# Attention output divided after the product with V instead of before it, in an eight-core fused layer, with the weight-sum loads and one variance moved

## The chip, the cores and the metric

One Trainium2 chip; the program runs on 8 cores (two dies of four) at once, every core on its own 1024 tokens. The metric is the device time of the slowest core in microseconds (us). Within a core five engines run their own instruction streams: TensorE (PE: matmuls, and PEld: its weight loads), VectorE (DVE), ScalarE (ACT), GpSimd (POOL) and SyncE (SP, which here only starts transfers; POOL starts transfers too). They meet through semaphores that the program writes out by hand.

## The reference

`x` is 4 x 2048 x 4096. Two residual blocks follow each other, each behind a layernorm without weights:

```python
q, k, v = x @ wq, x @ wk, x @ wv          # 32 query heads, 8 key/value heads of 128
q = q.reshape(b, 8, 4, s, 128).transpose(0, 2, 1, 3, 4)
scores = softmax(einsum('bghqd,bhdk->bhqk', q, k) / sqrt(128))   # the 4 query heads of a group add up
values = einsum('bhqk,bhkd->bhqd', scores, v)
attn = values.reshape(b, s, 1024) @ wo
...
base = x @ kernel + bias                                          # 4096 x 4096
delta = B_eff @ (A_eff @ x) + lora_B_shared @ (lora_A_shared @ x) # rank 32 each
x = x + attn(layernorm(x));  x = x + base(layernorm(x)) + delta(layernorm(x))
```

Because `scores` sums the four query heads before the softmax, the four slices of `wq` of a head are added first, and each core has 8 heads with 1024 queries against 2048 keys.

## The kernel before

A core computes K and V for the 2048 tokens of its sequence and Q for its own 1024. Everything is bf16 with fp32 sums. The program has four stages.

**Norms and first products.** The 2048 tokens come in, are centred, and the first K and V products run.

**Attention, 64 steps.** A step t is one head and 128 queries. PE does, in this order: the scores S(t) into `psS`, 4 matmuls of 512 columns (L1086); fill place 0; 8 transposes of the first half of P(t-1) into `psT` (L1097); fill place 1; 8 transposes of the second half (L1103); fill place 2; and the product with V for step t-1, 16 matmuls of 128 columns into `psO` (L1114). A fill is a part of a projection of a later head (table `FILL`, L939 for Q and K, L953 for V), 1.7 us of PE each, so that PE has work while the softmax of step t runs elsewhere. The softmax: DVE takes the row maxima (L712); ACT turns the first half of the transposed P out of `psT` (L858), then computes the exponential with its row sums (L863); DVE copies the second half of the transposed P (L717), takes the reciprocal of the sums (L721) and multiplies the whole of P by it (L723, 128 x 2048). ACT copies the product with V to `O_fm` (L870), which is laid out by head dimension x query as the next stage wants it. `psS` is single, so S(t+1) waits for the exponential of t; the transposes of step t-1 wait for the multiplied P; the product with V waits for the copy of `O_fm` before it.

DVE also has work that only has to be done sometime: sums of the rows of `wo` (`WSUM_AT`, L728, whose 16 parts come in by `wo_sum_in`, L397), the addition of the four `wq` slices of a head (`QADD_AT`, L748), and the gated sum of the LoRA matrices (`LORA_AT`, L757 and L760, whose parts `lst` SP loads two at a time). `lst` lies where the parts of `wo` lay (`wsb`), so SP waits for the last of the weight sums before its first load.

All projection weights come through a ring of five slots on POOL's queue; `slice_in` loads a slot as soon as its last user is done, `part_in` brings the further parts of `wq`. POOL runs its list in order: a load that waits holds those behind it.

**Output projection.** 66 items (`WO`): for each half c of 512 queries first a mean (`("m", c)`, L1046 and L1049), then 32 tiles of 8 matmuls (L1058). DVE adds the residual (L696) and subtracts the mean (L700), ACT squares (L843), and POOL adds the squares into `accq2` (L512 the first of a half, L515 the others). The first items stand in the fill places of the last steps (`WO_FILL`), the others behind the loop. `variance2(c)` (L1125) turns the 32 sums of a half into the variance; POOL cannot begin with the second half before `variance2(0)` has read the first.

**Last product.** 32 x 2 blocks of 32 matmuls (`ker_main`, L1141) with the 4096 x 4096 weights, which POOL loads into five buffers (`ker_in`, L504). The first three loads stand in POOL's list behind the 21st, 25th and 29th square of the second half (`n in (52, 56, 60)`), since the buffers are those of `wo`. LoRA products (L1155, L1144) go with them.

Of the kernel before, what the change touches and what calls it, by code (L numbers as in the profile page):

```python
# [112 lines left out]
for _t in range(57, 65):  # L113
    for _p in range(3):
        WO_FILL[(_t, _p)] = [_w]
        _w += 1
# [13 lines left out]
WSUM_AT = {6 + w * 23 // 15: w for w in range(16)}  # L130
# [8 lines left out]
def build_nc():  # L139
# [43 lines left out]
    stats = sb("stats", [128, 240], F32, 206.75)  # L183
# [14 lines left out]
    wo_sb = [sb(f"wo_sb{i}", [128, 4096], BF16, a) for i, a in enumerate(wo_at)]  # L198
    mB = sb("mB", [128, 1024], F32, 156)
# [18 lines left out]
    psTb = psT.bitcast(BF16)  # L218

# [3 lines left out]
    rC, sdc, mcol = stats[:, 0:16], stats[:, 16:18], stats[:, 224:232]  # L223
# [3 lines left out]
    wsp, wsum = stats[:, 80:208], stats[:, 208:216]  # L227
    wsh = stats[:, 216:220].bitcast(BF16)
    wsl = stats[:, 220:224].bitcast(BF16)
# [19 lines left out]
    with contextlib.ExitStack() as stx:  # L249
        def mk(nm):  # L250
            return stx.enter_context(nc.semaphore(nm))
# [18 lines left out]
        t_m, t_g, t_v, t_job, t_s, t_tr, t_o = (mk(n) for n in ("t_m", "t_g", "t_v", "t_job", "t_s", "t_tr", "t_o"))  # L270
        t_m2, t_wo, t_v2, t_ax, t_y = (mk(n) for n in ("t_m2", "t_wo", "t_v2", "t_ax", "t_y"))
# [94 lines left out]
        def run_gpsimd(e):  # L366
# [53 lines left out]
            slice_in(24)  # L420
            wo_sum_in(0)
            wo_sum_in(1)
# [6 lines left out]
            part_in(2, 0)  # L429
            part_in(2, 1)  # L430
            wo_sum_in(2)
            slice_in(28)
            wo_sum_in(3)
            part_in(2, 2)
            part_in(2, 3)
            wo_sum_in(4)
# [3 lines left out]
            wo_sum_in(5)  # L440
            part_in(2, 5)
            wo_sum_in(6)
            slice_in(29)
            part_in(3, 0)
            part_in(3, 1)
            wo_sum_in(7)
            slice_in(30)
            wo_sum_in(8)
            part_in(3, 2)
            wo_sum_in(9)  # L450
            part_in(3, 3)
            part_in(3, 4)
            slice_in(31)
            wo_sum_in(10)
            part_in(3, 5)
            wo_sum_in(11)
            part_in(4, 0)
            part_in(4, 1)
            wo_sum_in(12)
            wo_sum_in(13)  # L460
            part_in(4, 2)
            slice_in(34)
            part_in(4, 3)
            wo_sum_in(14)
            part_in(4, 4)
            wo_sum_in(15)
            part_in(4, 5)
            slice_in(32)
            slice_in(33)
            slice_in(35)  # L470
# [62 lines left out]
        def run_vector(e):  # L533
# [175 lines left out]
            for t in range(65):  # L709
# [8 lines left out]
                if t < 64:  # L718
                    e.wait_ge(a_e, t + 1)
                    r = rs[:, t % 2:t % 2 + 1]  # L720
                    mine(e.reciprocal(r, sexp[:, t % 2:t % 2 + 1]))  # L721
                    settle()
                    e.tensor_scalar(P_tm[t % 2][:, :], P_tm[t % 2][:, :], r, None, ALU.mult).then_inc(v_p, 1)  # L723
# [73 lines left out]
        def run_scalar(e):  # L797
# [88 lines left out]
        def run_tensor(e):  # L886
# [184 lines left out]

            for t in range(65):
# [33 lines left out]
                if t >= 1:  # L1106
                    if i >= 1:
                        e.wait_ge(a_o, i)
                    if qt == 0:
                        e.wait_ge(a_v, COPY_NO[JOB[("V", h // 2, 7, 1)]])  # L1110
                    for blk in range(16):
                        if blk == 8:
                            e.wait_ge(v_cp, i + 1)
                        ins = e.matmul(psO[:, 0:128], V_blk(blk, h * 128, (h + 1) * 128),  # L1114
                                       PT[blk // 8][:, (blk % 8) * 128:(blk % 8 + 1) * 128],
                                       start=(blk == 0), stop=(blk == 15))
                    ins.then_inc(t_o, 1)

# [8 lines left out]
            for w in range(N_WO_FILL, len(WO)):  # L1127
                wo_item(w)

# [28 lines left out]
            variance2(0)  # L1158
# [102 lines left out]
```

## Time and profile before

| what | us |
|---|---|
| three runs | 1725.41, 1564.13, 1665.61 (median 1665.61) |
| the profiled execution: its time, span of its slowest core | 1565.53, 1563.9 |
| spans of the eight cores | 1544.3 to 1563.9 |
| busy on the slowest core: PE, PEld, DVE, ACT, POOL | 1402.5, 841.6, 767.7, 288.4, 205.4 |

The trace is read on core 5, the slowest. The attention loop goes from 392.4 us (first scores) to 971.9 us, the output projection behind it to 1048.0, the last product from 1085.1 to the end. PE is busy for 90% of the span; in the 40 slices of the page every slice from the fourth on is at 0.6 or more, but for one that is at 0.2 (slice 28, 1056 to 1095 us), in which POOL is busy at 0.9. In the chain of work that ended last PE has 66%, transfers 13%, DVE 9%. A busy PE in the attention loop does not say that nothing waits there: the waits are short and many, and have to be read step by step.

### The profile page before, as it was taken

What the parts mean: (1) busy time and instruction counts of PE and PEld (TensorE: products, weight loads), DVE (VectorE), ACT (ScalarE), POOL (GpSimd) and SP (SyncE); (2) the same over time, 40 slices, a digit from 0 to 9 for tenths busy, and PEclk for the clock granted to TensorE, in tenths of its full rate; (3) what the DMA queues carried; (4) which work ended last, traced back from release to release, by engine and by line L of the source; (5) the groups of instructions that cost most, each with busy time, mean ns of one, the idle gap of its engine ahead of it and who ended that gap; (6) DMA issues with size and microseconds to landing.
All of it is one profiled execution on the core that took longest, in us unless ns stands there. A gap on an engine that the chain in (4) does not pass through costs nothing.

```text
span 1563.9 us, 24688 instructions; the slowest of 8 cores (1544.3 to 1563.9 us)
## 1 busy us (share of the span) xinstructions
PE 1402.5 (90%) x9528; PEld 841.6 (54%) x9528; DVE 767.7 (49%) x836; ACT 288.4 (18%) x407; POOL 205.4 (13%) x286
## 2 busy tenths in 40 slices
PE   2589999999799899999789689982999999999998
PEld 2378579886466477566545345431444444444444
DVE  4656535233467688677676669770312122122212
ACT  0000011110244344444333345103100000000000
POOL 0000101101001111010000025319100000000000
PEclk9689999999899999999989799995999999999999
DMA  8945947893959897886754966815866556655521
GB/s 206 241 119 134 218 81 170 121 215 48 167 83 155 138 147 117 157 175 143 170 139 98 187 203 197 293 14 66 173 155 130 121 130 138 128 121 131 128 61 41
DMA packets 73662, 221.33 MB, mean 142 GB/s; under 512 B 15888, under 2 KB 15888, under 8 KB 67344
## 3 DMA queue, kind: packets, MB, share of 16 engines
q0 software_dynamic: 35264, 117.98, 45.8%
q1 hardware_dynamic: 38288, 101.78, 20.0%
q8 instruction: 81, 1.33, 0.3%
q14 instruction: 29, 0.24, 0.1%
HBM read 312.01 MB, written 25.69 MB: 216 GB/s over the span
## 4 chain that ended last, share of the span: by engine, by line
PE 66%; DMA 13%; DVE 9%; issue 5%; ACT 3%; POOL 2%; DVEq 0%; SPq 0%; ACTq 0%; POOLq 0%
PE psS L1141 20%; PE psF L1141 9%; PE psF L939 8%; PE psF L953 6%; PE psS L939 5%; PE psS L953 4%; DVE stats L712 3%; PE psS L1058 3%; ACT P_tm L863 3%; PE psF L1058 2%; PE psS L1086 2%; DMA ring<-wq 2%; DMA ring<-wk 2%; DMA ring<-wv 2%; DMA lst<-lbt 2%
## 5 line engine op out<-in xcount | busy, mean ns | idle before, releaser
L939 PE MATMUL psF<-xc,ring 128*128 128x512 bf16 (+1 forms) x1184 | 266.6, 373 | 4.0 <-DVE xc L555 3.1
L1141 PE MATMUL psS<-xc,kbuf 128*128 128x512 bf16 x704 | 157.5, 382 | 37.1 <-DMA kbuf<-ker 37.1
L939 PEld LDWEIGHTS psF<-xc,ring 128*128 128x128 bf16 x1184 | 114.2, 100 | 116.3 <-issue 11.7
L789 DVE TENSOR_TENSOR psS<-psS,rB 128x512 f32<-128x512 f32 x44 | 30.7, 699 | 245.8 <-PE psS L1144 245.8
L712 DVE TENSOR_REDUCE stats<-psS 128x1 f32<-128x2048 f32 x64 | 146.1, 2283 | 5.7 <-PE psS L1086 5.5
L953 PE MATMUL psF<-ring,xc 128*128 128x256 bf16 x1184 | 140.9, 275 | 7.1 <-DMA ring<-wv 7.1
L863 ACT ACTIVATE P_tm<-psS,stats 128x2048 bf16<-128x2048 f32 x64 | 125.8, 1966 | 85.5 <-DVE stats L712 78.8
L1141 PEld LDWEIGHTS psS<-xc,kbuf 128*128 128x128 bf16 x704 | 69.3, 99 | 122.3 <-issue 40.9
L953 PEld LDWEIGHTS psF<-ring,xc 128*128 128x128 bf16 x1184 | 115.4, 99 | 25.3 <-issue 8.3
L939 PE MATMUL psS<-xc,ring 128*128 128x256 bf16 (+1 forms) x672 | 104.2, 320 | 23.7 <-DVE xc L555 12.1
L939 PEld LDWEIGHTS psS<-xc,ring 128*128 128x128 bf16 x672 | 69.8, 105 | 57.0 <-issue 28.1
L1141 PE MATMUL psS<-xc_1b,kbuf 128*128 128x512 bf16 x440 | 98.6, 379 | 0.0
L953 PE MATMUL psS<-ring,xc 128*128 128x256 bf16 x864 | 96.3, 273 | 0.0
L858 ACT ACTIVATE PT<-psT 128x1024 bf16<-128x1024 bf16 x64 | 65.5, 1024 | 162.6 <-PE psT L1097 162.6
L953 PEld LDWEIGHTS psS<-ring,xc 128*128 128x128 bf16 x864 | 84.4, 98 | 9.9
L515 POOL TENSOR_TENSOR accq<-accq,sq 128x512 f32<-128x512 f32 x62 | 83.9, 1353 | 35.7 <-ACT sq L843 28.6
L504 POOL DMA_DIRECT2D kbuf<-ker x64 | 33.9, 534 | 361.9 <-PE psS L1144 232.3
L1141 PEld LDWEIGHTS psS<-xc_1b,kbuf 128*128 128x128 bf16 x440 | 43.1, 98 | 51.9
L1141 PE MATMUL psF<-xc,kbuf 128*128 128x512 bf16 x320 | 70.7, 379 | 0.0
L1114 PE MATMUL psO<-PT,V_oth 128*128 128x128 bf16 x512 | 41.0, 226 | 32.7 <-DVE PT L717 32.4
L1058 PE MATMUL psF<-O_fm,wo_sb 128*128 128x512 bf16 x296 | 69.0, 380 | 0.2
L789 DVE TENSOR_TENSOR psF<-psF,rB 128x512 f32<-128x512 f32 x20 | 14.0, 699 | 111.4 <-PE psF L1144 111.4
(140 smaller groups left out, 1640.8 us busy)
## 6 DMA issues: line engine op xcount, KB each, us to landing
kbuf<-ker POOLq DMA_DIRECT2D x64, 512.0 KB, 7.8
stgA<-xln SPq DMA_DIRECT2D x24, 1024.0 KB, 15.1
qt<-wq POOLq DMA_DIRECT2D x42, 512.0 KB, 9.1
ring<-wk POOLq DMA_DIRECT2D x32, 512.0 KB, 13.0
ring<-wv POOLq DMA_DIRECT2D x32, 512.0 KB, 16.0
ring<-wq POOLq DMA_DIRECT2D x22, 512.0 KB, 10.9
wsb<-wo POOLq DMA_DIRECT2D x16, 512.0 KB, 7.2
lst<-lat SPq DMA_DIRECT2D x16, 512.0 KB, 7.9
```

What stands on the lines that cost most here:

```text
L504: e.dma_start(out=kbuf[o % 5][:, hf * 2048:(hf + 1) * 2048], in_=ker[o][:, hf * 2048:(hf + 1) * 2048]).then_inc(d_k[o % 5][hf], 16)
L515: ins = e.tensor_tensor(accq2[:, :], accq2[:, :], sq2[n % 2][:, :], ALU.add)
L712: e.tensor_reduce(nmx[:, t % 2:t % 2 + 1], psS[:, :], AX.X, ALU.max, negate=True).then_inc(v_mx, 1)
L789: mine(e.tensor_tensor(src, src, rB[:, c * 512:(c + 1) * 512], ALU.mult))
L858: e.activation(PT[0][:, :], psTb[:, :], AF.Copy).then_inc(a_cp, 1)
L863: e.activation(P_tm[t % 2][:, :], psS[:, :], AF.Exp, bias=nmx[:, t % 2:t % 2 + 1], accum_out=sexp[:, t % 2:t % 2 + 1]).then_inc(a_e, 1)
L939: ins = e.matmul(dst, ring[w][:, kc * 128:(kc + 1) * 128], x, start=(kc == 0), stop=(kc == 31))
L953: ins = e.matmul(bank(BANK[n])[:, 0:256], xc[:, LN_SLOT[unit], kc, (t % 2) * 128:(t % 2 + 1) * 128], ring[SLOT[s]][:, (kc % 16) * 256:(kc ...
L1058: ins = e.matmul(dst, wo_sb[ft // 4][:, (ft % 4) * 1024 + kc * 128:(ft % 4) * 1024 + (kc + 1) * 128], O_fm[kc][:, c * 512:(c + 1) * 512], ...
L1086: ins = e.matmul(psS[:, n * 512:(n + 1) * 512], Q_own[h % 2][:, qt * 128:(qt + 1) * 128], k, start=True, stop=True)
L1114: ins = e.matmul(psO[:, 0:128], V_blk(blk, h * 128, (h + 1) * 128), PT[blk // 8][:, (blk % 8) * 128:(blk % 8 + 1) * 128], start=(blk == 0) ...
L1141: e.matmul(bank(n % 6), kbuf[o % 5][:, kc * 128:(kc + 1) * 128], xc2(c, kc), start=(kc == 0), stop=False)
```

## The change

Six edits; the shortened diff follows them.

- P is no longer multiplied. DVE's reciprocal alone now releases step t (`v_p`), and the transposes wait for the exponential instead.
- The product with V swaps its operands: the transposed P is the stationary operand and V the moving one, so the result lies by query x head dimension. ACT multiplies it by the reciprocal in its copy to `On` (`o_scale`), one transpose per step brings it back (`o_turn`, into the second half of the `psO` bank), and ACT copies it to `O_fm` (`o_copy`). `o_scale(t-2)` stands at the head of ACT's step t, `o_turn(t-2)` behind fill place 0 of PE's step t, `o_copy(t-2)` at the end of ACT's step t.
- The first output-projection item stands in step 58 instead of 57: 21 items instead of 24 are fills.
- The weight sums go to steps 9 to 30 instead of 6 to 29, and their loads further back in POOL's list.
- In POOL's list `slice_in(21)` (the first V slice that a fill uses) now precedes `slice_in(24)` and the first two `wo_sum_in`.
- `variance2(0)` follows the item `("w", 1, 6)` instead of the last one.

```diff
-for _t in range(57, 65):
+for _t in range(58, 65):
     for _p in range(3):
         WO_FILL[(_t, _p)] = [_w]
...
-WSUM_AT = {6 + w * 23 // 15: w for w in range(16)}
+WSUM_AT = {9 + w * 21 // 15: w for w in range(16)}
...
             part_in(1, 0)
             part_in(1, 1)
-            slice_in(24)
-            wo_sum_in(0)
-            wo_sum_in(1)
             slice_in(21)
...
             part_in(2, 0)
+            slice_in(24)
             part_in(2, 1)
-            wo_sum_in(2)
+            wo_sum_in(0)
+            wo_sum_in(1)
...
                     e.wait_ge(a_e, t + 1)
                     r = rs[:, t % 2:t % 2 + 1]
-                    mine(e.reciprocal(r, sexp[:, t % 2:t % 2 + 1]))
-                    settle()
-                    e.tensor_scalar(P_tm[t % 2][:, :], P_tm[t % 2][:, :], r, None, ALU.mult).then_inc(v_p, 1)
+                    e.reciprocal(r, sexp[:, t % 2:t % 2 + 1]).then_inc(v_p, 1)
...
+            def o_scale(i):
+                e.wait_ge(t_o, i + 1)
+                e.wait_ge(v_p, i + 1)
+                if i >= 2:
+                    e.wait_ge(t_ot, i - 1)
+                e.activation(On[i % 2][:, :], psO[:, 0:128], AF.Copy, scale=rs[:, i % 2:i % 2 + 1]).then_inc(a_on, 1)
+            def o_copy(i):
+                h, qt = STEPS[i]
+                e.wait_ge(t_ot, i + 1)
+                e.activation(O_fm[h][:, qt * 128:(qt + 1) * 128], psOb[:, 512:640], AF.Copy).then_inc(a_o, 1)
             for t in range(65):
+                if t >= 2:
+                    o_scale(t - 2)
                 fills(t, 0)
...
                 fills(t, 1)
                 fills(t, 2)
-                if t >= 1:
-                    h, qt = STEPS[t - 1]
-                    e.wait_ge(t_o, t)
-                    e.activation(O_fm[h][:, qt * 128:(qt + 1) * 128], psO[:, 0:128], AF.Copy).then_inc(a_o, 1)
+                if t >= 2:
+                    o_copy(t - 2)
+            o_scale(63)
+            o_copy(63)
...
+            def o_turn(i):
+                e.wait_ge(a_on, i + 1)
+                e.transpose(psOb[:, 512:640], On[i % 2][:, :], idn[:, :]).then_inc(t_ot, 1)
...
                 fills(t, 0)
+                if t >= 2:
+                    o_turn(t - 2)
                 if t >= 1:
                     i = t - 1
-                    e.wait_ge(v_p, i + 1)
+                    e.wait_ge(a_e, i + 1)
...
                     if i >= 1:
                         e.wait_ge(a_o, i)
...
-                        ins = e.matmul(psO[:, 0:128], V_blk(blk, h * 128, (h + 1) * 128),
-                                       PT[blk // 8][:, (blk % 8) * 128:(blk % 8 + 1) * 128],
+                        ins = e.matmul(psO[:, 0:128], PT[blk // 8][:, (blk % 8) * 128:(blk % 8 + 1) * 128],
+                                       V_blk(blk, h * 128, (h + 1) * 128),
                                        start=(blk == 0), stop=(blk == 15))
...
             for w in range(N_WO_FILL, len(WO)):
                 wo_item(w)
+                if WO[w] == ("w", 1, 6):
+                    variance2(0)
...
-            variance2(0)
             ker_main(0, 0)
```

The wait `a_o >= i` ahead of the product with V is unchanged in its text. Before, its count was met by the copy at the end of ACT's step t-1; now it is met by `o_copy(t-2)`, which ACT does at the end of step t.

ACT's list in step 9, in which one V projection ends in fill place 0 and one in place 2 (`V_own` rows are the copies of finished V projections, `PT` the transposed P, `P_tm` the exponential). Before:

```order
63 L815 ACTIVATE V_own<-psF,stats 128x256
64 L858 ACTIVATE PT_99<-psT 128x1024
65 L863 ACTIVATE P_tm_98,stats<-psS,stats 128x2048
66 L815 ACTIVATE V_own<-psF,stats 128x256
67 L870 ACTIVATE O_fm_85<-psO 128x128
```

Now:

```order
69 L861 ACTIVATE On_111<-psO,stats 128x128
70 L816 ACTIVATE V_own<-psF,stats 128x256
71 L874 ACTIVATE PT_99<-psT 128x1024
72 L879 ACTIVATE P_tm_98,stats<-psS,stats 128x2048
73 L816 ACTIVATE V_own<-psF,stats 128x256
74 L866 ACTIVATE O_fm_84<-psO 128x128
```

The copy that the product with V of step 9 waits for (row 74) now stands behind the exponential and behind the V copy of place 2 of the same step.

DVE's list around steps 29 to 31 (`wsb` rows are weight sums, `lst` rows the LoRA sums, the `psS` row the maxima of the next step, `ring` the addition of `wq` slices). Before:

```order
310 L721 RECIPROCAL stats<-stats 128x1
311 L723 TENSOR_SCALAR P_tm_98<-P_tm_98,stats 128x2048
312 L728 TENSOR_REDUCE stats<-wsb_93 128x8
313 L732 TENSOR_REDUCE stats<-stats 128x8
314 L734 TENSOR_SCALAR stats<-stats 128x8
315 L736 CAST stats<-stats 128x8
316 L738 TENSOR_TENSOR stats<-stats 128x8
317 L712 TENSOR_REDUCE stats<-psS 128x1
318 L617 SCALAR_TENSOR_TENSOR Q_own_80<-psF,rB 128x512
319 L717 COPY PT_100<-psT 128x1024
320 L721 RECIPROCAL stats<-stats 128x1
321 L723 TENSOR_SCALAR P_tm_97<-P_tm_97,stats 128x2048
```

Before, the first LoRA rows follow these. Now:

```order
285 L724 RECIPROCAL stats<-stats 128x1
286 L729 TENSOR_REDUCE accq<-wsb_93 128x8
287 L733 TENSOR_REDUCE stats<-accq 128x8
288 L735 TENSOR_SCALAR stats<-stats 128x8
289 L737 CAST stats<-stats 128x8
290 L739 TENSOR_TENSOR stats<-stats 128x8
291 L758 TENSOR_SCALAR lacc<-lst_94,stats 128x1024
292 L761 SCALAR_TENSOR_TENSOR lacc<-lst_95,stats,lacc 128x1024
293 L715 TENSOR_REDUCE stats<-psS 128x1
```

A whole step lay between the last weight sum (row 312) and the first LoRA sum; now they stand in the same step, rows 286 and 291, with no row of another kind between them.

PE's list around `variance2(0)` (with its waits; `wo_sb` rows are output-projection items, `kbuf` the last product). Before:

```order
2281 L1058 MATMUL psF<-O_fm_90,wo_sb_109 128x512
2282 L1058 MATMUL psF<-O_fm_91,wo_sb_109 128x512
2283 L1125 MATMUL psT<-accq_121,onesf 128x512 [waits p_q2,v_cp]
2284 L1141 MATMUL psS<-xc_0_130,kbuf_136 128x512 [waits v_xn,d_k0a,v_c2]
2285 L1141 MATMUL psS<-xc_0_130,kbuf_136 128x512 [waits v_c2] x15
```

Now:

```order
2145 L1074 MATMUL psS<-O_fm_90,wo_sb_103 128x512
2146 L1074 MATMUL psS<-O_fm_91,wo_sb_103 128x512
2147 L1149 MATMUL psT<-accq_123,onesf 128x512 [waits p_q2,v_cp]
2148 L1074 MATMUL psS<-O_fm_84,wo_sb_103 128x512 [waits v_xn]
2149 L1074 MATMUL psS<-O_fm_85,wo_sb_103 128x512
```

25 items now stand between the variance of the first half and the last product.

## Rows read from the trace of the kernel before

**Rows 1.** Timeline of PE, 1043 to 1125: start, us, engine, line, names, count, idle before.

```profile
1046.97 1.02 PE L1125 MATMUL psT<-accq,onesf 128*128 128x512 f32 x2
1085.08 9.05 PE L1141 MATMUL psS<-xc,kbuf 128*128 128x512 bf16 x32 [37.09 <-DMA kbuf<-ker]
...
1117.87 7.08 PE L1141 MATMUL psS<-xc,kbuf 128*128 128x512 bf16 x32
```

**Rows 2.** Timeline of POOL, 930 to 1000 (first row) and 1000 to 1125.

```profile
973.13 15.84 POOL L515 TENSOR_TENSOR accq<-accq,sq 128x512 f32<-128x512 f32 x10 [1.32 <-ACT sq L843]
...
1049.34 22.36 POOL L515 TENSOR_TENSOR accq<-accq,sq 128x512 f32<-128x512 f32 x16
...
1079.36 1.11 POOL L504 DMA_DIRECT2D kbuf<-ker  x2
```

**Rows 3.** Timeline of POOL, 380 to 470.

```profile
393.12 1.05 POOL L373 DMA_DIRECT2D ring<-wv  x2 [4.78 <-PE psF L939]
```

**Rows 4.** Timeline of PE, 390 to 470: the stall in step 2.

```profile
418.26 1.86 PE L953 MATMUL psF<-ring,xc 128*128 128x256 bf16 x8 [5.65 <-DMA ring<-wv]
421.61 1.86 PE L953 MATMUL psF<-ring,xc 128*128 128x256 bf16 x8 [1.48 <-DMA ring<-wv]
```

**Rows 5.** Timeline of PE, 390 to 470: step 6, and the start of step 7.

```profile
450.25 0.59 PE L1086 MATMUL psS<-K_own,Q_own 128*128 128x512 bf16 x2
...
452.84 0.61 PE L1097 MATMUL psT<-idn,P_tm 128*128 128x128 bf16 x8
453.29 1.89 PE L939 MATMUL psF<-xc,ring 128*128 128x512 bf16 x8
...
457.19 0.61 PE L1114 MATMUL psO<-PT,V_own 128*128 128x128 bf16 x8
...
458.08 0.59 PE L1086 MATMUL psS<-K_own,Q_own 128*128 128x512 bf16 x2
```

**Rows 6.** Timeline of ACT, 440 to 470: a V copy, then step 6.

```profile
445.32 0.47 ACT L815 ACTIVATE V_own<-psF,stats 128x256 bf16<-128x256 f32 x1 [2.54 <-PE psF L953]
...
454.46 1.96 ACT L863 ACTIVATE P_tm<-psS,stats 128x2048 bf16<-128x2048 f32 x1
...
458.34 0.28 ACT L870 ACTIVATE O_fm<-psO 128x128 bf16<-128x128 f32 x1 [1.82 <-PE psO L1114]
```

**Rows 7.** Timeline of DVE, 470 to 550: step 10, with a weight sum and an addition.

```profile
484.84 2.28 DVE L712 TENSOR_REDUCE stats<-psS 128x1 f32<-128x2048 f32 x1
...
489.43 0.17 DVE L721 RECIPROCAL stats<-stats 128x1 f32<-128x1 f32 x1 [1.38 <-ACT P_tm L863]
...
490.37 2.28 DVE L728 TENSOR_REDUCE stats<-wsb 128x8 f32<-128x2048 bf16 x1
...
493.70 2.28 DVE L712 TENSOR_REDUCE stats<-psS 128x1 f32<-128x2048 f32 x1
```

**Rows 8.** Waits, 400 to 975: engine line <- releaser: us in total, times, longest.

```profile
PE psO L1114 <- DVE PT L717: 32.4, 14, 6.9
...
PE psS L1086 <- ACT P_tm L863: 13.8, 20, 1.4
```

**Rows 9.** Timeline of DVE, 630 to 710: steps 29 to 31.

```profile
650.03 2.28 DVE L728 TENSOR_REDUCE stats<-wsb 128x8 f32<-128x2048 bf16 x1
...
653.45 0.17 DVE L738 TENSOR_TENSOR stats<-stats 128x8 bf16<-128x8 f32 x1
...
662.07 0.75 DVE L757 TENSOR_SCALAR lacc<-lst,stats 128x1024 f32<-128x1024 f32 x1 [2.88 <-DMA lst<-lat]
...
664.68 2.28 DVE L712 TENSOR_REDUCE stats<-psS 128x1 f32<-128x2048 f32 x1
```

**Rows 10.** Timeline of PE, 870 to 975: the scores of steps 60 and 61.

```profile
929.88 0.59 PE L1086 MATMUL psS<-K_own,Q_own 128*128 128x512 bf16 x2
...
938.51 0.59 PE L1086 MATMUL psS<-K_own,Q_own 128*128 128x512 bf16 x2
```

**Rows 11.** Timeline of ACT, 862 to 1000: two squares in step 60.

```profile
936.65 1.14 ACT L843 ACTIVATE sq<-xc 128x512 f32<-128x512 bf16 x2
```

More of the change, by code:

```diff
@@ L182, in build_nc @@
     accq = sb("accq", [128, 256], F32, 205.75)
-    stats = sb("stats", [128, 240], F32, 206.75)
+    stats = sb("stats", [128, 112], F32, 206.75)
     V_own = sb("V_own", [128, 8 * 1024], BF16, 64)
@@ L198, in build_nc @@
     wo_sb = [sb(f"wo_sb{i}", [128, 4096], BF16, a) for i, a in enumerate(wo_at)]
+    On = [sb(f"On{i}", [128, 128], BF16, 207.25 + i / 4) for i in range(2)]
     mB = sb("mB", [128, 1024], F32, 156)
@@ L218, in build_nc @@
     psTb = psT.bitcast(BF16)
+    psOb = psO.bitcast(BF16)
     def bank(b):
         return psS[:, b * 512:(b + 1) * 512] if b < 4 else psF[:, (b - 4) * 512:(b - 3) * 512]
-    rC, sdc, mcol = stats[:, 0:16], stats[:, 16:18], stats[:, 224:232]
+    rC, sdc, mcol = stats[:, 0:16], stats[:, 16:18], stats[:, 96:104]
     nmx, sexp, rs = stats[:, 20:22], stats[:, 22:24], stats[:, 24:26]
@@ L226, in build_nc @@
     gate_s, bias_s = stats[:, 32:48], stats[:, 48:80]
-    wsp, wsum = stats[:, 80:208], stats[:, 208:216]
-    wsh = stats[:, 216:220].bitcast(BF16)
-    wsl = stats[:, 220:224].bitcast(BF16)
+    wsp, wsum = accq[:, 0:128], stats[:, 80:88]
+    wsh = stats[:, 88:92].bitcast(BF16)
+    wsl = stats[:, 92:96].bitcast(BF16)
     def xc2(c, kc):
@@ L270, in build_nc @@
         t_m, t_g, t_v, t_job, t_s, t_tr, t_o = (mk(n) for n in ("t_m", "t_g", "t_v", "t_job", "t_s", "t_tr", "t_o"))
+        t_ot, a_on = mk("t_ot"), mk("a_on")
         t_m2, t_wo, t_v2, t_ax, t_y = (mk(n) for n in ("t_m2", "t_wo", "t_v2", "t_ax", "t_y"))
@@ L429, in run_gpsimd @@
             part_in(2, 0)
+            slice_in(24)
             part_in(2, 1)
-            wo_sum_in(2)
+            wo_sum_in(0)
+            wo_sum_in(1)
             slice_in(28)
-            wo_sum_in(3)
             part_in(2, 2)
             part_in(2, 3)
-            wo_sum_in(4)
+            wo_sum_in(2)
             part_in(2, 4)
@@ L439, in run_gpsimd @@
             slice_in(27)
-            wo_sum_in(5)
+            wo_sum_in(3)
             part_in(2, 5)
-            wo_sum_in(6)
+            wo_sum_in(4)
             slice_in(29)
@@ L445, in run_gpsimd @@
             part_in(3, 1)
+            wo_sum_in(5)
+            wo_sum_in(6)
+            slice_in(30)
+            part_in(3, 2)
             wo_sum_in(7)
-            slice_in(30)
+            part_in(3, 3)
             wo_sum_in(8)
-            part_in(3, 2)
-            wo_sum_in(9)
-            part_in(3, 3)
             part_in(3, 4)
             slice_in(31)
+            wo_sum_in(9)
+            part_in(3, 5)
+            part_in(4, 0)
             wo_sum_in(10)
-            part_in(3, 5)
+            part_in(4, 1)
             wo_sum_in(11)
[L457 to L460, printed above, removed]
             part_in(4, 2)
             slice_in(34)
+            wo_sum_in(12)
             part_in(4, 3)
+            wo_sum_in(13)
+            part_in(4, 4)
             wo_sum_in(14)
-            part_in(4, 4)
-            wo_sum_in(15)
             part_in(4, 5)
@@ L469, in run_gpsimd @@
             slice_in(33)
+            wo_sum_in(15)
             slice_in(35)
@@ L1113, in run_tensor @@
                             e.wait_ge(v_cp, i + 1)
-                        ins = e.matmul(psO[:, 0:128], V_blk(blk, h * 128, (h + 1) * 128),
-                                       PT[blk // 8][:, (blk % 8) * 128:(blk % 8 + 1) * 128],
+                        ins = e.matmul(psO[:, 0:128], PT[blk // 8][:, (blk % 8) * 128:(blk % 8 + 1) * 128],
+                                       V_blk(blk, h * 128, (h + 1) * 128),
                                        start=(blk == 0), stop=(blk == 15))
                     ins.then_inc(t_o, 1)
+            o_turn(63)
             def variance2(c):
```

## Prediction, made before the changed kernel ran

> **What bounds the kernel now.** First the 40 slices of the page: PE is busy nearly everywhere, so a gain has to come from places where it stands still, and slice 28 is the one large place. The timeline of PE there [rows 1] shows why: after `variance2(0)` at 1046.97 it idles 37.09 us for the first weights of the last product. The weights are not slow. Their load stands in POOL's list behind 21 squares of the second half, and POOL may begin these only after `variance2(0)`: 16 adds take 22.36, and the load is issued at 1079.36 [rows 2], 5.7 before PE resumes. So the chain there is variance, squares on POOL, load, product. PE then runs its first block at half rate, 9.05 against 7.08 later [rows 1].
>
> Second the attention loop, by single steps. A step with three fills takes 7.83 (450.25 to 458.08) [rows 5], all PE work: two fills and eight transposes take 3.90 from 453.29 to 457.19, so a fill is 1.73 and eight transposes 0.45. The softmax fits beside it: the exponential starts 4.21 after the scores and lasts 1.96 [rows 5, 6]. DVE decides only where it has more to do: from maximum to reciprocal 4.59, reciprocal and multiplication of P 0.94, a weight sum and an addition 3.33, in all 8.86 [rows 7]. Over the loop PE waited 32.4 us in 14 waits for DVE's copy of the transposed P and 13.8 in 20 for the exponential [rows 8]. The 14 waits are few and long (up to 6.9): DVE was held by a transfer before it. The 20 short ones are a slow step.
>
> The sum is made against the profiled execution, 1565.5 us. That is 1.4 above the lowest of the three runs shown and 100 below their median, 1665.61; the forecast stands beside such an execution, not beside that median.
>
> **The change, part by part.**
>
> *Variance moved: -38.* After `variance2(0)` PE now has 25 items of 8 matmuls, 25 x 1.73 = 43.2 us [rows 5]. POOL needs in that time 21 adds, two small loads (1079.36 minus the 16 adds' end at 1071.7 minus four adds at 1.40 leaves 2.1 [rows 2]), and 5.7 for the landing. Beside a working DVE ten adds took 15.84, 1.58 each, alone 1.40 [rows 2]. 21 x 1.58 + 2.1 + 5.7 + 1.2 to start = 42.2. So the weights are there just before PE is. What remains is the wait for DVE's last addition, about 1. PE does not wait at the variance itself: POOL runs three items behind by the table, some 5 us, and the second mean and seven items, 16 us, stand between. Saved: 37.1 + 2.0 (half rate) - 1.0 = 38. Bounds: -40 with no rest, -30 if POOL's adds in company cost 2.0.
>
> *First V slice ahead: -10.* In step 2 PE waited 5.65 and 1.48 for it, and ran 8 matmuls of 256 columns in 1.86, as long as 8 of 512 columns take at full rate [rows 4, 5]: 7.1 of idle and about 3 of half rate. The slice was issued at 393.12 [rows 3] and cannot go earlier, as its slot is in use until then; but four loads (`slice_in(24)`, two `wo_sum_in`) no longer run ahead of it. The 28.5 us to its landing shrink by about a third, to 412, when PE comes. Bounds -6 and -11.
>
> *P not multiplied: -2.5.* DVE loses 64 x 0.67 to 0.94, up to 60 us, but PE was idle for it only in the short waits. A step with sum and addition falls from 8.86 to 4.59 + 0.27 + 3.33 = 8.2 [rows 7], still over PE's 7.89, so such steps in a row still lose 0.3 each (before: 1.0). And the room for a late DVE shrinks. Before, the exponential of t had to be done when S(t+1) came. Now `o_copy(t-2)`, behind that exponential in ACT's list, must be done when the product with V comes, 0.9 earlier, and copy and wake-up take 0.28 [rows 6] + 0.15. In a plain step the copy is ready at 4.21 + 1.96 + 0.2 + 0.28 + 0.15 = 6.8 and PE comes at 6.94 + 0.06: it fits by 0.2. In a step in which DVE is late, the path maximum, exponential, copy, product, scores is 1.0 longer than maximum, exponential, scores was. About six steps are held by transfers, each about 0.3 to 1.0 dearer, with a quicker recovery behind them. Bounds: -10 if nearly all of the 13.8 goes, +6 if only the longer path shows.
>
> *One transpose more: +3.6.* Eight take 0.45 [rows 5], so 64 x 0.056. ACT's `o_scale` is over long before PE, which does 0.87 of scores and mostly a fill first. Bounds: 3.6, and 64 x 0.45 = 29 if a lone transpose cost what eight do. The Trainium skill ("TensorE: Matmul & The Clock Gate", Part 4: PE-mode transpose) speaks against this part of the change: it gives about 275 ns for one 128 x 128 transpose within a kernel; by that the item would be 17.6 and the whole sum 1543. The row contradicts it for a train of eight, and a lone one among matmuls is nearest to that row.
>
> *V copies ahead of `o_copy`: +6.6.* Six of the 24 V projections end in fill place 2 (step 9 is shown in the order). Their copy cannot start before PE's fill ends, and now `o_copy` and the product with V stand behind it: 0.47 + 0.28 [rows 6] and three wake-ups, 1.1 each. Bounds 3 and 8.
>
> *Weight sums to step 30: +7.* From the last weight sum to SP's release took 3.6 (650.03 to 653.6), from there to the first `lst` 8.4, and the next maximum came 14.65 after the sum began [rows 9]. Before, that time contained a whole softmax: step 30's exponential ended about 8.2 in, so the maximum of step 31 came 6.5 after it. Now the sum begins after the exponential of step 30, and the maximum of 31 comes 0.27 + 14.65 = 14.9 after it. 8.4 later, less what the slack of that step still takes: +7. Bounds 0 (if SP's first loads land as the sums end) and +9.
>
> *Output projection one step later: -3.* Step 57 goes bare and passes under the wait for the first residual tiles, which in the trace of before held step 57 by itself (one of the 14 waits [rows 8]): one step of 8.63 [rows 10] less; three items more behind the loop, 3 x 1.73 = 5.2. The steps themselves do not gain: two squares, 1.14 [rows 11], stand ahead of `o_copy`, so 6.2 + 0.2 + 1.14 + 0.28 + 0.15 + 0.89 = 8.9 at worst, against 8.63. Bounds -5 and +2.
>
> Sum: -38 - 10 - 2.5 + 3.6 + 6.6 + 7 - 3 = -36.3, so 1565.5 - 36 = 1529. The attention loop gives nothing; all of it comes from the idle slice.
>
> **Rivals.**
>
> *POOL does not keep up* (0.12). The squares of the second half run beside DVE, which they did not. For it: 1.58 against 1.40 [rows 2]. At 2.0 each, 21 x 0.42 = 9 more before the load: 1538. Against it: the ten adds at 1.58 were measured in the same company.
>
> *The copy decides every step; slower* (0.07). The new chain fits by 0.2 in a plain step. It decides from the point where ACT's part of a step is 0.2 longer than counted, for instance if `o_scale` at its head delays the copy of the transposed P. With 1.1 more, as in the steps with a V copy, 56 steps pay up to 0.9, +50: 1579, slower than before. Against it: `o_scale` has the 3.0 us before the first transposes end, and needs 0.5.
>
> *DVE was worth more* (0.16). The long waits shrink with the earlier additions, the first LoRA load comes under the sums, and the loop gives back some 12 to 15: 1515. For it: 46 us of waits in rows 8. Against it: the long ones end with a transfer.
>
> *A lone transpose does not stream* (0.05). It has its own weight load, between operands of other work. At half of what eight take, 0.22, it costs 64 x 0.22 = 14 instead of 3.6: 1540. The page named above would have it still dearer.
>
> **How the numbers follow.** The forecast has 0.60, with 1517 to 1541 as its own range: the parts' bounds rarely fall on one side together. 2% of 1565.5 is 31, about what a measurement of this kernel can tell from no change, so the line is at 1534. Of the 0.60 about three quarters lie below it; with the 0.16 of the third rival that is 0.62 for faster by over 2%. The rest of the forecast and the rivals at 1538 and 1540, and most of the slower one, are within 2%: 0.35. Slower by over 2% needs 1.2 us in every step: 0.03. The range is 1513 to 1552: it takes in the third rival's middle and all but the slower one.
>
> **What would show it.** The idle of 37 before the last product at 1 or 2, and no slice at 0.2; POOL's squares of the second half ending before PE's last item plus 15. No wait for `wv` in step 2. Full steps at 7.9, those with a V copy in place 2 at about 9. A wait of about 11 in step 31 that ends with DVE. ACT's `o_copy`, not DVE, as the releaser of short waits ahead of the product with V. The prediction is wrong if full steps are above 8.3, if PE waits at `variance2(0)`, or if the first weights land more than 3 us after PE wants them.

## The result, and the profile after

The changed kernel takes 1521.76 us in the median of its first four runs (1516.03 to 1524.69). Against the kernel before its ratio is 0.9721, 95% interval [0.9663, 0.9778]; a second set of runs, beside the experiments, gave 0.9734 [0.9708, 0.976]. So it is 2.7 to 2.8% faster, some 42 to 44 us, and its profiled execution (1524.69, span 1523.1) stands 41 below that of before. The executions of before at 1665.61 and 1725.41 fell in a slower state, which some executions of either kernel show, and are in no ratio here; without such executions before stands at 1564 to 1571.

The page of after, slowest core (core 3). First the two rows of the 40 slices, then three groups by line: busy us, mean ns, idle time before them and its releaser.

```profile
PE   2589999999999899989889779998999999999998
...
POOL 0000100110011111100000004686000000000000
...
L1167 PE MATMUL psS<-xc,kbuf 128*128 128x512 bf16 x704 | 157.0, 381 | 6.0 <-DVE xt L699 6.0
...
L1136 PE MATMUL psO<-V_own,PT 128*128 128x128 bf16 x512 | 41.8, 228 | 51.0 <-ACT O_fm L866 51.0
...
L720 DVE COPY PT<-psT 128x1024 bf16<-128x1024 bf16 x64 | 44.0, 687 | 56.3 <-PE psT L1125 56.3
```

The slice at 0.2 is gone from PE's row. POOL's work on squares, 9 tenths of the slice in which PE stood still before, now lies at 4 to 8 tenths in slices 25 to 28, beside PE's items. PE's waits in the attention loop, 380 to 960 (us in total, times, longest):

```profile
PE psO L1136 <- ACT O_fm L866: 51.0, 29, 7.3
PE psT L1125 <- ACT PT L874: 2.5, 2, 1.3
PE psO L1136 <- DVE PT L720: 2.4, 1, 2.4
PE psS L1106 <- ACT P_tm L879: 0.8, 1, 0.8
```

These answer to [rows 8]: the waits for DVE's copy and for the exponential have become waits for ACT's `o_copy`. Their sum has hardly moved: 32.4 and 13.8 before, 51.0 now. That names the last link, not the cause: the long ones are still steps in which a transfer holds DVE, and `o_copy` stands behind the late exponential.

A plain step, PE's timeline: the scores, a fill, the lone transpose, eight transposes, and the next step's scores.

```profile
445.53 0.59 PE L1106 MATMUL psS<-K_own,Q_own 128*128 128x512 bf16 x2
...
448.12 0.22 PE L1090 MATMUL psO<-idn,On 128*128 128x128 bf16 x1
448.18 0.61 PE L1119 MATMUL psT<-idn,P_tm 128*128 128x128 bf16 x8
...
453.42 0.59 PE L1106 MATMUL psS<-K_own,Q_own 128*128 128x512 bf16 x2
```

The record of `o_turn` is 0.22 long, but the next transpose starts 0.06 after its start; the step takes 7.89 against 7.83 in [rows 5]. Step 9, with a V copy in place 2, ACT first, then PE:

```profile
468.73 0.47 ACT L816 ACTIVATE V_own<-psF,stats 128x256 bf16<-128x256 f32 x1 [1.02 <-PE psF L969]
469.11 0.27 ACT L866 ACTIVATE O_fm<-psO 128x128 bf16<-128x128 bf16 x1
```
```profile
469.62 0.61 PE L1136 MATMUL psO<-V_own,PT 128*128 128x128 bf16 x8 [1.04 <-ACT O_fm L866]
```

And the start of the last product, PE's timeline, beside POOL's load for it:

```profile
994.72 1.02 PE L1149 MATMUL psT<-accq,onesf 128*128 128x512 f32 x2
1044.87 8.48 PE L1167 MATMUL psS<-xc,kbuf 128*128 128x512 bf16 x32 [5.97 <-DVE xt L699]
```
```profile
1031.90 1.11 POOL L507 DMA_DIRECT2D kbuf<-ker  x2
```

The wait of 37.09 in [rows 1] is down to 5.97, and what ends it is no longer a transfer. POOL issued the weights 13 us before PE resumed. DVE's last addition is late. That became the first question.

The lateness is not the same on every core of this execution. On cores 1, 3 and 7 DVE waited 7.8 to 8.9 us for residual tiles ahead of the second mean, PE waited 5.8 to 6.0 at the last product, and its first block took 8.4 to 8.6. On the other five DVE waited 3.5 to 5.9, PE 1.3 to 2.0, and the block took 7.07.

### The profile page after: what moved, and what is told of

Read it like the earlier page. It is cut to its first block, busy times and chain, and to the rows that moved or that the text cites. A ratio compares the mean times of both kernels' runs of the same rounds, so it can differ in the third digit from the quotient of the medians.

```text
span 1523.1 us, 25006 instructions; the slowest of 8 cores (1500.7 to 1523.1 us)
## 1 busy us (share of the span) xinstructions
PE 1397.0 (92%) x9592; PEld 842.3 (55%) x9592; DVE 733.8 (48%) x772; ACT 305.7 (20%) x471; POOL 209.2 (14%) x286
## 4 chain that ended last, share of the span: by engine, by line
PE 67%; DMA 14%; DVE 8%; issue 7%; ACT 2%; POOL 0%; SPq 0%; DVEq 0%; ACTq 0%; POOLq 0%
PE psS L1167 20%; PE psF L955 11%; PE psF L1167 9%; PE psS L955 5%; PE psF L969 5%; PE psS L969 4%; PE psO L1136 3%; PE psS L1106 3%; DMA xt<-xres 2%; DMA ring<-wq 2%; DVE stats L715 2%; DMA qt<-wq 2%; DMA ring<-wk 2%; DMA lst<-lbt 2%; DMA lst<-lat 2%
## 5 line engine op out<-in xcount | busy, mean ns | idle before, releaser
L518 POOL TENSOR_TENSOR accq<-accq,sq 128x512 f32<-128x512 f32 x62 | 88.8, 1433 | 38.5 <-ACT sq L844 31.6
L1136 PE MATMUL psO<-V_own,PT 128*128 128x128 bf16 x512 | 41.8, 228 | 51.0 <-ACT O_fm L866 51.0
L1136 PEld LDWEIGHTS psO<-V_own,PT 128*128 128x128 bf16 x512 | 34.0, 102 | 68.8 <-issue 62.2
L720 DVE COPY PT<-psT 128x1024 bf16<-128x1024 bf16 x64 | 44.0, 687 | 56.3 <-PE psT L1125 56.3
## 6 DMA issues: line engine op xcount, KB each, us to landing
ring<-wk POOLq DMA_DIRECT2D x32, 512.0 KB, 11.6
ring<-wq POOLq DMA_DIRECT2D x22, 512.0 KB, 10.4
```

Source lines behind the costliest of these rows:

```text
L518: ins = e.tensor_tensor(accq2[:, :], accq2[:, :], sq2[n % 2][:, :], ALU.add)
L720: e.tensor_copy(PT[1][:, :], psTb[:, :]).then_inc(v_cp, 1)
L1136: ins = e.matmul(psO[:, 0:128], PT[blk // 8][:, (blk % 8) * 128:(blk % 8 + 1) * 128], V_blk(blk, h * 128, (h + 1) * 128), start=(blk == 0) ...
```

## The experiments

Twelve runs follow, made in three sets of four; every set had its own runs of the kernel before (about 1568 us). Differences in us are ratio differences times 1568, also where the two kernels ran in different sets; by the intervals such a difference is uncertain by some 5 us, so the smaller ones below rest on the traces as much as on the ratios. "Loss" of a step is the time from its scores to the next ones, less 7.83.

**The variance alone** (on the kernel before):

```diff
                 wo_item(w)
+                if WO[w] == ("w", 1, 6):
+                    variance2(0)
...
-            variance2(0)
             ker_main(0, 0)
```

> The kernel before with variance2(0) moved behind the eighth item of the second half, and nothing else. Theory A (the idle slice is worth 32, not 38: DVE comes late to the last product, since POOL's adds beside it stretch its subtraction from 0.69 to 0.98 and it cannot make up what the residual tiles cost it): about -32, ratio 0.980, PE waits 4 to 6 us ahead of the last product and the releaser is DVE's addition. The forecast's own term: -38, ratio 0.976, a wait of 1 to 2. Rival (much of the gain of the whole change came from this place and the loop gave nothing): -42, ratio 0.973.

Ratio 0.9758 [0.9739, 0.9777], -38. On core 7:

```profile
1053.25 7.07 PE L1143 MATMUL psS<-xc,kbuf 128*128 128x512 bf16 x32 [1.32 <-DVE xt L696]
```

On this core, the slowest, theory A's rest did not come, and the forecast's own term held: a rest of 1.3, the first block at full speed. DVE does wait for residual tiles here (4.91 us), but then runs beside an idle POOL, 8.27 us from its wait for the variance, and catches up. Core 0 of the same execution, where DVE waited 7.8 us for tiles, has the late start all the same:

```profile
1048.86 8.61 PE L1143 MATMUL psS<-xc,kbuf 128*128 128x512 bf16 x32 [4.31 <-DVE xt L696]
```

The other seven cores waited 3.4 to 5.6 for tiles and 1.3 to 2.0 at the last product. So the late start does not need the other five edits; how late the tiles come differs from core to core, and here the slowest core was not one of the late ones.

**The V slice alone** (on the kernel before):

```diff
+            slice_in(21)
             slice_in(24)
             wo_sum_in(0)
             wo_sum_in(1)
...
-            slice_in(21)
```

> The kernel before with the load of the first V slice of step 2 put ahead of the Q slice and the two weight-sum loads in POOL's list, and nothing else. Theory A: step 2 loses its 10 us, -10, ratio 0.994, no wait for wv in step 2. Rival (the loads that stood ahead now come late themselves and are waited for in steps 4 to 8): 0 to -4, ratio 0.998 or more, with new waits for wq or for DVE's weight sums there.

0.9993 [0.9981, 1.0006]: nothing. Step 2 lost its stall, but steps 3 and 4 took it over, 7.9 and 2.8 on core 3. POOL's list, DVE and PE:

```profile
393.27 1.06 POOL L373 DMA_DIRECT2D ring<-wv  x2 [11.44 <-PE psF L939]
394.30 1.09 POOL L373 DMA_DIRECT2D ring<-wk  x2
395.34 1.10 POOL L397 DMA_DIRECT2D wsb<-wo  x2
402.21 0.53 POOL L381 DMA_DIRECT2D qt<-wq  x1 [5.77 <-DVE ring L748]
```
```profile
424.66 1.22 DVE L748 TENSOR_TENSOR ring<-ring,qt 128x2048 bf16<-128x2048 bf16 x1 [9.88 <-DMA qt<-wq]
```
```profile
428.83 1.01 PE L1114 MATMUL psO<-PT,V_oth 128*128 128x128 bf16 x8 [5.99 <-DVE PT L717]
```

The slice now comes first, but the next slice (24, a K slice by its row, where the expectations say Q) and two sum loads still stand ahead of the part of `wq` that DVE adds next; DVE waits 9.88 for that part, and PE for DVE. Before, on the same core, DVE waited as long for it:

```profile
425.65 1.23 DVE L748 TENSOR_TENSOR ring<-ring,qt 128x2048 bf16<-128x2048 bf16 x1 [10.13 <-DMA qt<-wq]
```

That addition began 17.53 after the scores of step 2 before, and 17.27 after them here. So the edit did not make this part later: it was as late already, behind PE's stall for V, and came to light when that stall went. The rival held in its number; a load that comes later than it did, as it has it, is not what the rows show.

**The same place, from the other side** (on the changed kernel): slice 24 and two sum loads put back ahead of the V slice.

```diff
+            slice_in(24)
+            wo_sum_in(0)
+            wo_sum_in(1)
             slice_in(21)
...
-            slice_in(24)
             part_in(2, 1)
-            wo_sum_in(0)
-            wo_sum_in(1)
```

> The changed kernel with the Q slice and the first two weight-sum loads put back ahead of the V slice of step 2 in POOL's list, and nothing else. Theory A (the order was worth what the forecast said, once the loads of Q parts are no longer pushed back by it): about +10 against the changed kernel, ratio 0.978 to 0.979, with a wait of 5 to 7 for wv in step 2. Rival (as in the run with that load alone moved, nothing): within 2 of the changed kernel, ratio 0.972 to 0.973.

No ratio is on record for it. Two executions took 1535.6 and 1536.77 (the profiled one), beside 1521.55 to 1531.52 of the changed kernel in the same set: 9 more between the means, and 4 to 15 by their spread. In the trace step 2 loses 9.8 to 10.4 again on cores 0, 2, 4 and 6, which are the slowest here, and 6.3 to 7.3 on the others; PE on core 4:

```profile
417.46 1.87 PE L969 MATMUL psF<-ring,xc 128*128 128x256 bf16 x8 [5.96 <-DMA ring<-wv]
```

So the gain in this place is near the 10 of theory A, but it belongs to the whole new list, which moves the other loads behind the parts of `wq` as well; the slice's place ahead alone gave nothing.

**P undivided alone** (the changed kernel with the variance, POOL's list and the sums' steps as before):

```diff
-WSUM_AT = {9 + w * 21 // 15: w for w in range(16)}
+WSUM_AT = {6 + w * 23 // 15: w for w in range(16)}
...
-                if WO[w] == ("w", 1, 6):
-                    variance2(0)
...
+            variance2(0)
             ker_main(0, 0)
```

(and POOL's list of before)

> The kernel after with the variance at its old place, the old list of POOL and the old steps of the weight sums: only P is left undivided, with O by queries, the division in ScalarE's copy, the transpose, and the output projection a step later. Theory A (the lighter DVE gives back 7 in steps 44 to 48 where the LoRA transfers hold it, and 5 to 9 at the late output projection; the V copies cost 6.6 and the transposes 3.6): -2 to -6, ratio 0.996 to 0.999. The forecast's terms: -2.5 + 3.6 + 6.6 - 3 = +5, ratio 1.003. Rival (DVE was worth more): -12 or better, ratio below 0.993.

1.0007 [0.9989, 1.0025]: +1, between theory A and the forecast's +5; the interval, -2 to +4, excludes -6 and, just, +5. The first scores to the last take 550.7 to 557.4 on cores 1, 3 and 5, against 552.8 to 563.3 before; from the last scores to the last product 135.1 to 137.1 against 129.3 to 130.6, since three items more stand there. On these cores steps 44 to 48 lose 2 to 4 instead of 10 to 11, the late ones 57 and 58 4.5 to 7.2 instead of 17 to 20; the V steps pay 1.2 each. Large terms of both signs cancel.

**Three turns** (on the changed kernel):

```diff
-                e.transpose(psOb[:, 512:640], On[i % 2][:, :], idn[:, :]).then_inc(t_ot, 1)
+                for _ in range(3):
+                    ins = e.transpose(psOb[:, 512:640], On[i % 2][:, :], idn[:, :])
+                ins.then_inc(t_ot, 1)
```

> The kernel after with the turn of O issued three times in each step, on the same operand and place. Theory A (a lone transpose streams at 0.055 us): 128 more of them, +7 against the kernel after, ratio to the kernel before 0.977. Rival (a lone transpose costs 0.22 us or, by the Trainium skill, page TensorE: Matmul & The Clock Gate, Part 4, about 0.275): +28 to +35, ratio 0.990 to 0.995.

0.9766 [0.9736, 0.9796], +5 against 0.9734. For 128 more transposes that is 0.04 us each with an uncertainty of about as much; 0.22 each (+28) is excluded. Plain steps tell it more closely: 8.00 here (step 6, core 3) against 7.89 in the changed kernel, 0.055 for each of two. With the 0.06 of the lone one above, the rate of the row holds for a lone transpose too. The 275 ns that the Trainium skill ("TensorE: Matmul & The Clock Gate", Part 4: PE-mode transpose) gives for one within a kernel do not show in the length of these steps.

**The changed kernel again**:

> The changed kernel itself, beside the next three and on the same chip, so that they can be held against it. By its first runs: ratio 0.972. By the parts alone (variance 0.9758, P undivided 1.0007, V slice 0.9993), if they simply add: 0.976, and then the sums' later steps would be worth nothing; at 0.972 some 6 us are left that only the parts together give.

0.9734, -42. The parts alone add to -38, 0.976. So new list and later sums together give about -4, on record only as that remainder: some -9 at step 2 and some +3 at step 31 (below) stand in it, and whatever the late start at the last product costs more than in the variance alone.

**The copy early** (on the changed kernel):

```diff
+                if t >= 2:
+                    o_copy(t - 2)
                 fills(t, 1)
                 fills(t, 2)
-                if t >= 2:
-                    o_copy(t - 2)
```

> The changed kernel with ScalarE's copy of the turned O issued right behind the exponential, ahead of the V copies and the squares of its step, and nothing else. Theory A (those stood ahead of it and cost six V steps 1.2 each and five late steps 0.7 each): -9 against the changed kernel, ratio 0.966, plain steps unchanged, and short waits for O_fm only where DVE is late. Rival (the copy was not the last thing waited for: the scores' wait for the exponential or the product's for DVE's copy of P takes its place): -3 or less, ratio 0.970 or more.

0.9692 [0.9675, 0.9708], -6.6, between the two expectations. Of the six V steps 3, 9, 19, 25 and 35 are back at the plain length or within 0.3 of it, and step 40 goes from 0.6 to 0.3; the late steps 59 to 62, which have squares, lose nothing where they lost 0.7 (and 0.3 to 0.8 before the change). PE's waits, 380 to 960:

```profile
PE psO L1136 <- ACT O_fm L866: 42.9, 17, 8.3
```

Of 29 waits 17 are left, of 51.0 us 42.9; nothing took their place. The steps that still lose are those of a late DVE.

**Tiles first** (on the changed kernel): the lateness at the last product.

```diff
-                if n == 24:
+                if n == 26:
                     e.wait_ge(t_o, 64)
                     for i in (0, 1):
                         e.dma_start(out=xt1[i][:, :], in_=xres[1, i]).then_inc(d_x1[i], 16)
```

> The changed kernel with SyncE's first two loads of 1 MB for the second half put behind the last three loads of residual tiles of the first half (two turns of its loop later), and nothing else. Theory A (DVE comes 6 late to the last product because it waited 8.5 us for those tiles, which queue behind the 2 MB, and POOL's company keeps it from making that up): DVE's waits for residual tiles shrink from 8.5 to 3 or less, the wait ahead of the last product from 6 to 1 or 2, -5 against the changed kernel, ratio 0.969. Rival (the queues are full in that stretch in any order, and the 1 MB tiles come late instead): 0, ratio 0.972, with the wait moved to the first tile of the second half.

0.9702 [0.968, 0.9724], -5.0, as theory A has it, and no core waits more than 1.5 at the last product.

**Narrow adds** (on the changed kernel) takes the other half of the mechanism away: POOL adds 8 of the 512 columns of each square in the second half, and leaves out the rest of its variance.

```diff
-                    ins = e.tensor_tensor(accq2[:, :], accq2[:, :], sq2[n % 2][:, :], ALU.add)
+                    wd = 512 if n < 32 else 8
+                    ins = e.tensor_tensor(accq2[:, 0:wd], accq2[:, 0:wd], sq2[n % 2][:, 0:wd], ALU.add)
```

> The changed kernel with POOL's adds of the second half's squares over 8 of 512 columns (the second variance is then not the reference's); ScalarE's squares, all waits and loads stay. Theory A (POOL's adds stretch DVE's subtraction beside them from 0.69 to 0.98, so DVE's pair takes 1.68 against PE's 1.73 and cannot make up its delay of 6): the subtraction at 0.69 in that stretch, the wait ahead of the last product 1 to 2 instead of 5.9, first block near 7.1, -5 to -7 against the changed kernel, ratio 0.969 to 0.970. Rival (DVE is held by its transfers alone): subtraction still 0.98 or the wait still 5 to 6, ratio 0.973.

0.9697 [0.9677, 0.9716], -5.8, as theory A has it; every core waits 1.15 at the last product. DVE's timelines in the second half, the changed kernel, then tiles first, then narrow adds; behind each, PE's start of the last product:

```profile
984.02 0.69 DVE L699 TENSOR_TENSOR xt<-xt,psF 128x512 f32<-128x512 f32 x1 [5.57 <-DMA xt<-xres]
...
1013.81 0.67 DVE L699 TENSOR_TENSOR xt<-xt,psS 128x512 f32<-128x512 f32 x1
1014.58 0.98 DVE L703 TENSOR_TENSOR xc_1b<-xt,mB 128x512 bf16<-128x512 f32 x1
1015.49 0.68 DVE L699 TENSOR_TENSOR xt<-xt,psF 128x512 f32<-128x512 f32 x1
```
```profile
1014.24 0.69 DVE L699 TENSOR_TENSOR xt<-xt,psS 128x512 f32<-128x512 f32 x1 [0.24 <-PE psS L1074]
1015.03 0.69 DVE L703 TENSOR_TENSOR xc_1b<-xt,mB 128x512 bf16<-128x512 f32 x1
1015.97 0.69 DVE L699 TENSOR_TENSOR xt<-xt,psF 128x512 f32<-128x512 f32 x1 [0.24 <-PE psF L1074]
...
1044.96 7.07 PE L1167 MATMUL psS<-xc,kbuf 128*128 128x512 bf16 x32 [1.48 <-DMA kbuf<-ker]
```
```profile
1014.93 0.70 DVE L704 TENSOR_TENSOR xc_1b<-xt,mB 128x512 bf16<-128x512 f32 x1
1015.86 0.69 DVE L700 TENSOR_TENSOR xt<-xt,psF 128x512 f32<-128x512 f32 x1 [0.23 <-PE psF L1075]
...
1042.81 7.07 PE L1168 MATMUL psS<-xc,kbuf 128*128 128x512 bf16 x32 [1.15 <-DVE xt L700]
```

In the changed kernel DVE runs without a gap at 1.68 a pair (1013.81 to 1015.49). PE brings an item every 1.73, so a delay of 6 shrinks by 0.05 an item and lives to the end. With the tiles in time DVE waits for PE in every item (0.24), its subtraction takes 0.69, and POOL's adds are as many and as wide as before. With narrow adds the tiles come as late as ever (8.1 us of waits), but DVE makes it up. So both are needed: a late tile, and POOL's company, which takes away the means to catch up. The wait that is left with tiles first is one for the weights on this core: POOL could begin the second half only at 1000.52 and issued their load at 1037.52, 7.4 before PE began.

**Sums one step earlier** (on the changed kernel): `WSUM_AT = {8 + w * 21 // 15 ...}` for 9.

> The changed kernel with its weight sums one step earlier (the last at step 29 instead of 30), and nothing else. Theory A (the move to step 30 put the sums' end, SP's release and the first LoRA transfer behind the exponential of step 30 and cost about 4 at step 31): steps 31 and 32 lose 5 instead of 9 to 10, -4 against the changed kernel, ratio 0.971. The forecast's term: -7, ratio 0.969. Rival (the earlier loads now press on the Q parts, and a step before pays): 0, ratio 0.973.

0.9714 [0.9688, 0.974], -3, which alone is not apart from zero. In the trace steps 31 and 32 lose 2.9 and 6.1 (cores 3 and 5) against 9.3 and 10.3. Step 25 pays 1.2 more there, but on cores 1 and 7 steps 25 and 26 together pay 5 to 6 more, since DVE now comes to a weight sum before its load has landed; core 7, the slowest:

```profile
609.42 2.29 DVE L729 TENSOR_REDUCE accq<-wsb 128x8 f32<-128x2048 bf16 x1 [4.82 <-DMA wsb<-wo]
```

So what step 31 gives back is in part paid in step 25, as the rival has it, though for a sum's load and not for the parts of `wq`. Of the three prices theory A's 4 is nearest.

**Copy and tiles, and all three**:

> The changed kernel with both edits: the copy of the turned O right behind the exponential, and the two 1 MB loads behind the last residual tiles. If they add (-6.6 and -5): ratio 0.966. Rival (with the loop over earlier, the residual tiles are late again and DVE carries that to the last product): 0.969, as with the copy alone.

> The same with the weight sums one step earlier as well. If all three add (-6.6, -5, -4): ratio 0.9635, about 1511 us. Rival (the sums give nothing, or what they give returns as a longer wait for LoRA transfers or residual tiles): 0.966 or more.

0.966 [0.9644, 0.9675] and 0.9644 [0.9626, 0.9661]. The first two add (-11.6, as -6.6 and -5.0); the sums add -2.5 on top, as near to nothing as their own -3; step 25 pays here too, 4.83 of waiting for the same load on core 3. PE at the last product with all three:

```profile
1034.80 7.07 PE L1167 MATMUL psS<-xc,kbuf 128*128 128x512 bf16 x32 [1.31 <-DVE xt L699]
```

The kernel with all three takes 1512.37 us (1511.36 to 1514.16), 56 less than before and 14 less than the changed kernel by the ratios.

## Why the prediction was right or wrong

**Total and base.** 1529 against a profiled execution of 1565.5 is -2.3%; measured are -2.7 to -2.8%, 1516 to 1532 us. Set beside the 1665.61 of the three runs shown, the same 1529 reads as -8.2%, and a drop of that size does not exist: against the median the base is the step that failed, 100 us above what the kernel before takes. The prediction said that it stands beside the lower execution; it did not say that the median is no measure of the kernel, and whoever takes the ratio from it is wrong by three times. Within the sum itself three steps failed: what is left at the last product, the V slice, and the weight sums. Besides, one relief was under-sized. The errors do not all lie on one side; that the total came out near is in part luck.

**Variance moved, -38.** The size is right for the edit alone (-38). In the whole kernel the step that failed is "What remains is the wait for DVE's last addition, about 1": 5.97 were left on the slowest core, and the first block began at half rate. The prediction counted that POOL is slowed by DVE (1.58 for 1.40) and never asked what POOL does to DVE, nor whether DVE comes late to the second half. Without POOL beside it DVE's pair takes 1.39, well under an item's 1.73, and a delay is made up; beside POOL it is 1.68. DVE's timeline in the trace of before, at a place where POOL adds, shows it:

```profile
977.05 0.98 DVE L700 TENSOR_TENSOR xc<-xt,mB 128x512 bf16<-128x512 f32 x1
```

POOL, on which the bound of -30 and the first rival rested, kept up: its load was issued 7.0 before PE's last item ended (1031.90, 1038.9).

**First V slice ahead, -10.** This step failed as argued. Alone it is worth -1, since the part of `wq` behind it was as late and then holds PE through DVE. In the whole kernel the place gains some 9, near the forecast's 10, because the list also moves three loads behind these parts; that the size came out is luck as far as the argument goes. The prediction looked at who stood ahead of the slice, not at who else waited behind the same loads.

**P not multiplied -2.5, one transpose more +3.6, V copies +6.6, projection later -3.** Together +4.7 forecast, +1 measured. The V copies: some 1.2 in each of the six steps, as forecast. The early copy gave back 6.6 for these and the late steps together. The transpose: 0.06 a step, as the row says. What was under-sized is DVE's relief where a transfer has already made it late: steps 44 to 48, in which LoRA parts and additions follow each other, lose 7 to 8 less. The late steps 57 and 58 lose 12 to 13 less, of which 5.2 comes back as three items behind the loop: -7 where the forecast had -3. How much of that is the later projection and how much the lighter DVE, no run parts. The relief is the third rival's mechanism, at part of its size; the forecast's "the long ones end with a transfer" was true of the first long wait and not of the steps behind it, where DVE has to catch up and now can.

**Weight sums, +7.** Over-sized. The wait in steps 31 and 32 comes, but steps 31 and 32 lost some 5 before as well, and undoing the move gives back 3, not clear of zero. In the changed kernel the first `lst` is added 3.7 after the sums' release, not 8.4, about half the way to the case of the lower bound.

**The copy decides every step.** Did not happen: plain steps are 7.89. **POOL does not keep up**, **a lone transpose does not stream**: neither did.

The sum came out near because what it missed lies on opposite sides: some 5 too much gain at the last product; some 4 too little each for the sums and for P undivided, where the LoRA steps and the late steps gave more. The parts as measured add up to the total only within their noise. Two readings that were possible from the trace would have mended the largest: who else waits behind the loads in POOL's list, and how DVE's subtraction behaves wherever POOL adds beside it.

## What to carry to other kernels

Behind the first wait for a queue a second may stand that does not show yet: before a load is credited with moving ahead, name the next reader behind the same loads, and look how late it already is. A wait that is emptied leaves a rest set by whoever was just behind, so ask whether that engine can still make up a delay in its new company, as a pair of 1.68 against items of 1.73 keeps a delay that 1.39 would clear. On an engine that executes in order, put the short instruction that another engine waits for ahead of the long ones that nobody waits for: one moved copy gave 6.6 us here.

## What the runs showed of the hardware

DVE's subtraction, which reads two SBUF operands, took 0.98 beside POOL's adds when DVE ran without a gap, and 0.69 beside the same adds when it waited 0.24 for PE in every item; with adds of 8 columns it was 0.69 to 0.73, and 0.69 also where DVE ran without a gap there (1000.36 to 1008.11). DVE's addition, one of whose operands lies in PSUM, stayed at 0.67 to 0.69 in all of them. That the moment in POOL's rhythm decides is a reading that no run tests by itself; the tiles-first rows fit it, since there the subtraction goes from 0.69 to 0.97 right after POOL's adds paused for a load's issue (1037.52, 1.11 long), with one of 1.28 between. The Trainium skill ("SBUF — State Buffer", section "SBUF: two separate sides") says that a DVE operation with two SBUF inputs and a GpSimd operation that reads SBUF take turns at a shared port pair: the one that starts first keeps it for its whole length, and the other is blocked. The runs agree on which instruction suffers. The usual loss of 0.29 is well below a whole add of 1.65; three subtractions of the changed kernel, at 997.05, 1033.21 and 1040.60, took 1.65 to 1.73.

The granted clock around the wait at the last product in the changed kernel (window, its length, PE's busy time and instructions, granted clock, DMA share, GB/s):

```profile
1037.00:1039.00 2.00, 1.90 (x9) 1.00 0.97 139
1039.00:1044.80 5.80, 0.00 (x0) 0.67 0.88 140
1044.87:1047.00 2.13, 2.13 (x6) 0.50 1.04 198
1047.00:1050.00 3.00, 3.00 (x14) 0.87 0.86 111
1050.00:1053.40 3.40, 3.40 (x17) 1.00 1.06 195
```

PE was idle for 5.97, the clock fell from 2.4 to 1.2 GHz within that idle time, stayed there for the first matmuls and came back within the block, which took 8.48 for 7.07. After waits of 1.15 to 1.48 the block took 7.07. So the last few microseconds of a wait cost more than their length.
